# Shared expert of a mixture-of-experts layer: down products taken block by block into kept accumulators, first two blocks inside the attention's tail

**Trace summary.** One profiled execution on the slowest core, in us unless ns is written; L12 is line 12 of the kernel. 1 busy time (PEld: TensorE's weight loads), 2 busy tenths in 40 slices (PEclk: granted clock), 3 DMA queues, 4 the chain that ended last, 5 costly groups with the idle time before them and its releaser, 6 DMA issues.

```text
span 481.9 us, 12506 instructions
## 1 busy us (share of the span) xinstructions
PE 379.2 (79%) x4066; PEld 330.4 (69%) x4067; DVE 322.9 (67%) x987; ACT 189.7 (39%) x570; POOL 204.7 (42%) x313
## 2 busy tenths in 40 slices
PE   4689987999989998997998448687698877888600
PEld 4589975877777787775776338577697777778500
DVE  2999974458977899999999558353555444444347
ACT  3445541235534444453334233142422455555500
POOL 5533314243563655647542314767200154445500
PEclk9999996559978999999599557898988898989955
DMA  7232336755362736466411019422400044324166
GB/s 277 80 97 77 98 75 143 204 103 83 57 136 43 136 81 138 79 111 121 67 57 28 0 57 387 184 64 69 121 2 0 15 126 122 110 82 134 36 182 218
DMA packets 49455, 50.58 MB, mean 105 GB/s; under 512 B 31210, under 2 KB 41198, under 8 KB 49280
## 3 DMA queue, kind: packets, MB, share of 16 engines
q1 hardware_dynamic: 42496, 34.84, 29.5%
q0 software_dynamic: 6912, 15.13, 10.7%
HBM read 23.59 MB, written 15.34 MB: 81 GB/s over the span
## 4 chain that ended last, share of the span: by engine, by line
PE 41%; DVE 27%; issue 14%; POOL 6%; DMA 4%; ACT 4%; SPq 2%; POOLq 0%; DVEq 0%; ACTq 0%
PE bank L1103 25%; PE bank L1187 3%; PE bank L1174 3%; PE bank L1114 3%; DVE att L928 2%; DVE smax L899 2%; PE bank L1257 2%; DVE Sm L906 2%; PE bank L1165 2%; DVE hn L830 2%; DVE h L1093 1%; PE bank L1160 1%; DMA xr<-xt 1%; DVE h L1091 1%; DVE hs_l L1054 1%
## 5 line engine op out<-in xcount | busy, mean ns | idle before, releaser
L606 POOL DMA_INDIRECT picked<-by,bx x40 | 39.2, 981 | 78.1 <-ACT by L779 61.5
L695 ACT ACTIVATE PT<-bank 98x512 f32<-98x512 f32 x64 | 38.0, 593 | 43.2 <-PE bank L1174 42.8
L899 DVE TENSOR_REDUCE smax<-bank 128x8 f32<-128x392 f32 x64 | 35.9, 560 | 28.2 <-PE bank L1165 27.2
L1174 PE MATMUL bank<-cs,Sm 128*98 128x128 f32 x256 | 47.8, 317 | 6.2 <-DVE Sm L906 6.0
L1187 PE MATMUL bank<-vx,PT 98*64 98x64 f32 x1024 | 50.4, 248 | 0.0
L1187 PEld LDWEIGHTS bank<-vx,PT 98*64 98x64 f32 x1024 | 40.9, 157 | 10.4 <-issue 7.3
L600 POOL DMA_INDIRECT slots_x<-hn2x,slot_u x32 | 35.7, 1115 | 18.2 <-issue 9.1
L550 POOL DMA_DIRECT2D vx<-vst x64 | 34.6, 564 | 19.9 <-ACT vst L664 11.5
L506 POOL TENSOR_TENSOR x_l<-xr,x_h 128x588 fp32r<-128x588 f32 x16 | 24.3, 1522 | 33.6 <-ACT x_h L627 32.8
L1070 DVE TENSOR_TENSOR bxT_l<-bank,bxT_h 128x256 fp32r<-128x256 f32 x40 | 17.0, 425 | 30.5 <-ACT bxT_h L762 25.1
L1114 PE MATMUL bank<-wt_h,x_h 128*98 128x256 f32 x96 | 28.2, 294 | 11.6 <-DVE wt_l L789 6.8
(11 more groups left out here) (192 smaller groups left out, 1188.3 us busy)
## 6 DMA issues: line engine op xcount, KB each, us to landing
we_raw<-we SPq DMA_DIRECT2D x12, 512.0 KB, 6.8
slots_x<-pad POOLq DMA_DIRECT2D x8, 642.5 KB, 6.7
bx<-slots_x SPq DMA_DIRECT2D x40, 128.5 KB
xr<-xt SPq DMA_DIRECT2D x16, 294.0 KB, 2.8
Qs<-parts SPq DMA_DIRECT2D x96, 49.0 KB
Ks<-parts SPq DMA_DIRECT2D x96, 49.0 KB
vx<-vst POOLq DMA_DIRECT2D x64, 52.1 KB, 3.1
yt<-picked SPq DMA_DIRECT2D x16, 196.0 KB
```

The costliest lines, as they stand in the source:

```text
L606: G.indirect_dma_start(out=picked, out_offset=bass.IndirectOffsetOnAxis(ap=bx[b % BX][:].bitcast(U32)[:, D:ROW], axis=0), in_=by[b % 4][:] ...
L695: A.activation(PT[b][:].rearrange("p a t -> p (a t)"), bank[2][0:TT, :], ACT.Exp).then_inc(exped, 1)
L899: V.tensor_reduce(smax[b][:], s3, AX.X, ALU.max).then_inc(maxed, 1)
L1174: last = T.transpose(bank[2][0:TT, m * 128:(m + 1) * 128], Sm[b][:, m, :], ident)
```

**Timings so far.**

| | us |
|---|---|
| median of 3 runs | 479.91 |
| lowest and highest of them | 477.45, 481.89 |
| profiled execution, its own time | 483.56 |
| span of the profiled execution, first to last instruction | 481.9 |
| busy: PE / PEld / DVE / ACT / POOL | 379.2 / 330.4 / 322.9 / 189.7 / 204.7 |

**Computes.**

```python
h = tok(x, W, b)                                    # 32 x 49 x 256
h = h + attn(layernorm(h), ...)                     # 16 heads, causal
xt = layernorm(h).reshape(-1, 256)
gates = softmax(xt @ Wg.T)                          # 16 experts
scores, inds = top_k(gates, 2); scores /= scores.sum(-1)
y = sum over the 2 chosen experts of scores * expert(xt)      # hidden size 128
shared = silu(xt @ Ws_gate.T) * (xt @ Ws_up.T) @ Ws_down.T    # hidden size 512
return h + y + sigmoid(xt @ Wsg.T) * shared
```

**Change tried.** The shared expert is written anew around single units.

- TensorE: `shared_in(u, half)` takes gate or up products of one unit into banks 0 to 3. `shared_down(u)` takes the down products of one block for all four token tiles of the chunk, 12 matmuls, into four accumulators in banks 4 and 5 (two in each bank); only the first matmul in each bank starts a new sum, and the sum is kept over the four blocks. The order is in(u), then down(u - 2). Before a chunk's first down product it waits for the sums of the chunk before.
- `attention` gets a kind of step called "end", run in the last round alone. In it TensorE takes in(0) (gate at k = 0, up at k = 2) and in(1) (k = 3), and ACT takes silu(0) and silu(1) at k = 5.
- `count`, the two counting matmuls, stands between gate and up products of unit 3.
- DVE: the products and low parts of units 0 to 3 (`shared_mult`, `shared_lo`) are laid between the steps of the routing; the weights and `sig` (5 small instructions) move behind the product of unit 4. From unit 4 on each unit is product, low part, at every fourth unit the four sums of the chunk before (`shared_acc`), and one split piece of the expert weights.
- ACT: silu, high part, and from unit 4 on one split piece per unit. The two exponentials `ed` and `ez` move behind the high part of unit 3.
- Buffers: two `sgl`; `hs_raw` has a slot for each of the four blocks and lies under `hs_l`, so the low part is made in place. `hs_h`, `hs_l` and `sgl` lie where `hT_h`, `hT_l`, `wa_h` and `wa_l` of the attention were; the routing's small tiles and `bx` follow, then the expert weights.

```diff
...
+            def shared_silu(u):
+                act.wait_ge(sh_g, u + 1)
+                need(act, sh_h, u - 1)
+                A.activation(sgl[u % 2][:], bank[2 * (u % 2)][:, 0:SH], ACT.Silu).then_inc(sh_silu, 1)
+            def early_silu(k):
+                if k == 5:
+                    shared_silu(0)
+                    shared_silu(1)
...
+            for u in range(NU):
+                if u >= 2:
+                    shared_silu(u)
+                shared_hi(u)
+                if u == SB - 1:
+                    act.wait_ge(gate_diff, 1)
+                    A.activation(ed[:], dl[:], ACT.Exp).then_inc(e_exp, 1)
+                    A.activation(ez[:], logits[:, :, E], ACT.Exp, scale=-1.0).then_inc(e_exp, 1)
+                if u >= FIRST_SPLIT:
+                    split_expert(u - FIRST_SPLIT)
...
+            def shared_mult(u):
+                dve.wait_ge(sh_silu, u + 1)
+                dve.wait_ge(sh_u, u + 1)
+                need(dve, sh_dn, u - SB + 1)
+                V.tensor_tensor(hs_raw[:, u % SB, :], sgl[u % 2][:], bank[2 * (u % 2) + 1][:, 0:SH], ALU.mult).then_inc(sh_h, 1)
+            def shared_lo(u):
+                dve.wait_ge(sh_hi, u + 1)
+                V.tensor_tensor(hs_l[:, u % SB, :], hs_raw[:, u % SB, :], hs_h[:, u % SB, :].bitcast(F32), ALU.subtract).then_inc(sh_lo, 1)
+            shared_mult(0)
             for i in range(12, NT):
                 top2(i)
...
             V.tensor_tensor(both[:], oh[:, 0], oh[:, 1], ALU.add).then_inc(chosen, 1)
-            dve.wait_ge(e_exp, 2)
-            link(V.tensor_scalar(ed1[:], ed[:], 1.0, None, ALU.add))
...
+            shared_mult(1)
+            shared_lo(0)
             dve.wait_ge(counted, 1)
...
             link(V.tensor_copy(nblk[:], cnts[:]))
+            shared_lo(1)
...
             link(V.scalar_tensor_tensor(slot2[:], bc(base[:].unsqueeze(2), [TT, E, NT]), float(BLK), slotf[:], ALU.mult, ALU.add))
+            shared_mult(2)
...
             V.tensor_copy(slot_u[:], slotr[:]).then_inc(slots_known, 1)
+            shared_lo(2)
+            shared_mult(3)
...
             link(V.tensor_scalar(eid[:].rearrange("p a b -> p (a b)"), esum[:], float(E - 1), None, ALU.min))
+            shared_lo(3)
...
+            def shared_acc(c):
+                for t in range(4 * c, 4 * c + 4):
+                    dve.wait_ge(sh_dn, SB * c + SB)
+                    V.scalar_tensor_tensor(h_of(t), bank[4 + t % 4 // 2][0:TT, t % 2 * D:t % 2 * D + D], sig[:, t:t + 1], h_of(t),
+                                           ALU.mult, ALU.add).then_inc(sh_acc, 1)
+            shared_mult(SB)
+            dve.wait_ge(e_exp, 2)
+            link(V.tensor_scalar(ed1[:], ed[:], 1.0, None, ALU.add))
...
+            for u in range(SB, NU):
+                if u > SB:
+                    shared_mult(u)
+                shared_lo(u)
+                if u % SB == 1:
+                    shared_acc(u // SB - 1)
+                if u >= FIRST_SPLIT:
+                    split_expert(u - FIRST_SPLIT)
+            shared_acc(NSH - 1)
...
+            def early_shared(k):
+                if k == 0:
+                    pe.wait_ge(wsh_lo, NS)
+                    pe.wait_ge(h2T_lo, 4)
+                    pe.wait_ge(centred, 8 * NCHUNK)
+                    shared_in(0, 0)
+                elif k == 2:
+                    shared_in(0, 1)
+                elif k == 3:
+                    pe.wait_ge(exped, 8 * NCHUNK)
+                    pe.wait_ge(rest1, 4 * NCHUNK)
+                    shared_in(1, 0)
+                    shared_in(1, 1)
...
+            pe.wait_ge(h2T_lo, NT)
+            pe.wait_ge(on_done, 8 * NCHUNK)
+            def shared_down(u):
+                c, b = u // SB, u % SB
+                pe.wait_ge(sh_lo, u + 1)
                 for tt in range(4):
...
+                    if b == 0 and tt % 2 == 0:
+                        need(pe, sh_acc, 4 * c - 2 + tt)
+                    hh, hl = hs_h[:, b, tt * TT:(tt + 1) * TT], hs_l[:, b, tt * TT:(tt + 1) * TT]
+                    wh, wl = (w[:, SGU + b * D:SGU + (b + 1) * D] for w in (wsh_h, wsh_l))
+                    for q, (lhs, rhs) in enumerate(((hh, wh), (hh, wl), (hl, wh))):
+                        last = T.matmul(bank[4 + tt // 2][0:TT, tt % 2 * D:tt % 2 * D + D], lhs, rhs, start=(b == 0 and q == 0 and tt % 2 == 0),
+                                        stop=(b == SB - 1 and q == 2), skip_group_check=True)
+                last.then_inc(sh_dn, 1)
+            for u in range(2, NU + 2):
+                if u < NU:
+                    shared_in(u, 0)
+                    if u == 3:
+                        count()
+                    shared_in(u, 1)
+                shared_down(u - 2)
```

More of the change, by code:

```diff
@@ L175, in build @@
         neglam = ea("neglam", [128, 1])
-        hT_h = ea("hT_h", [128, KD, TOK], F32R)
-        hT_l = ea("hT_l", [128, KD, TOK], F32R)
         vst = ea("vst", [TT, NT, HP, VW])
@@ L222, in build @@
         la = late.take
+        sgl = [la(f"sgl{n}", [128, SH]) for n in range(2)]
+        hs_h = la("hs_h", [128, SB, SH], F32R)
+        hs_raw = Zone(late.at, ceiling).take("hs_raw", [128, SB, SH])
+        hs_l = la("hs_l", [128, SB, SH], F32R)
+        assert late.at <= spent
+        routed = Zone(late.at, ceiling)
+        bx = [la(f"bx{n}", [BLK, ROW]) for n in range(BX)]
+        routed.end = late.at
         we_h = la("we_h", [128, WE], F32R)
@@ L225, in build @@
         we_l = la("we_l", [128, WE], F32R)
-        sgl = la("sgl", [128, SH])
-        hs = la("hs", [128, SH])
-        hs_h = la("hs_h", [128, SB, SH], F32R)
-        hs_l = la("hs_l", [128, SB, SH], F32R)
-        ma = Zone(late.at, ceiling).take
+        ma = routed.take
         ixf = ma("ixf", [TT, TOPK, NT])
@@ L251, in build @@
         ez1 = ma("ez1", [TT, NT])
-        bx = [la(f"bx{n}", [BLK, ROW]) for n in range(BX)]
         ba = Zone(kept.at, shared.at).take
@@ L391, in half @@
                             step(c + 1, m + 8, 1 - cc)
+                    elif kind == "end":
+                        if isinstance(c, int) and c == NCHUNK:
+                            step(k)
                     else:
@@ L727, in post @@
                                  bank[7 - b][0:TT, 0:E + 1], ACT.Copy).then_inc(logit_done, 1)
-            attention(act, ("qk", 2, part_1), ("qk", 1, part_0), ("half", 1, exp_half), ("post", post), ("half", 0, split_shared))
-            act.wait_ge(gate_diff, 1)
-            A.activation(ed[:], dl[:], ACT.Exp).then_inc(e_exp, 1)
-            A.activation(ez[:], logits[:, :, E], ACT.Exp, scale=-1.0).then_inc(e_exp, 1)
+            attention(act, ("qk", 2, part_1), ("qk", 1, part_0), ("half", 1, exp_half), ("post", post), ("half", 0, split_shared),
+                      ("end", early_silu))
             def split_expert(n):
@@ new lines, in _, with count @@
+            attention(pe, ("half", 0, scores), ("half", 1, turn), ("post", post), ("half", 2, weigh), ("qk", 0, qk),
+                      ("end", early_shared))
+            def count():
+                pe.wait_ge(chosen, 1)
+                pe.wait_ge(logit_done, NT)
+                pe.wait_ge(h2T_done, NT)
+                rhs = both[:].rearrange("p e i -> p (e i)")
+                T.matmul(bank[6][0:TT, 0:E * NT], up_bf[0:TT, 0:TT], rhs, start=True, stop=True)
+                T.matmul(bank[7][0:TT, 0:E * NT], one_bf[0:TT, 0:TT], rhs, start=True, stop=True).then_inc(counted, 1)
```

89 lines of the change are left out of this document (21 added, 68 removed).

**Predicted.** TensorE's waits and half clock in the shared stage were taken to bound the kernel. First block from 374.3 to 352.0 saves 22.3 us, taking the profiled 483.56 to 461.3, or 458 us on the runs' median scale; range 452 to 467.

**Effect.** Change in run time: -4.2%.

The changed kernel takes 460.44 us (median of 4 runs, 456.35 to 466.37) where the kernel before, run beside it, took 478.79 (median of 4, 477.45 to 481.89): a ratio of 0.958, 95% interval 0.947 to 0.969. The forecast was 458 in a range of 452 to 467. The profiled execution after took 458.12 us, 456.4 of it span.

The account below looks back on a forecast made before the run.

Parts of the forecast that it names:

- (a): Attention's tail: in(0) and in(1) fill TensorE's idle time; taken as 0, ends -1.4 and +0.5 us (+4 without cover).
- the walk: Shared stage: unit-by-unit timing of DVE and TensorE, from mult(4) at 303.8 to the last shared sums at 348.8 us.
- (b): Routing chain: scan 3.5 us late, chain to `slot_u` 1.0 longer; first `bx` issue 347.8, landed 349.9.
- (c): Activation tables on ACT: weight exponentials between silu(3) and silu(4) cost two more loads of 1.28 us, 1.4 on the path.
- (d): Units 4 to 15: DVE and TensorE level, four units taking 14.35 and 14.2 us; shared sums end at 348.8.
- (e): Shared stage: allowance for clock drops and stalls, 0 to 12 us possible, 3.2 added, giving 352.0.
- R3: Shared stage: TensorE at half clock throughout, ending at 387, 13 us later than before; time 493; chance 0.04.
- (f): Routed blocks and final sum behind the shared stage: untouched, not slowed by just-in-time loads, no change.
- R1: Shared stage: idle and clock loss stay in part, 10 to 12 us instead of 3.2; time 464 to 466; chance 0.2.
- R2: Scatter becomes the gate: routing 7 to 9 us late instead of 4.5; time 458 to 460; chance 0.1.
- R4: Tail: in(0) and in(1) hold up the last transposes, all behind 4 us later; time 462; chance 0.07.
- R5: No change: something behind the first block, such as `picked` round trips, sets the end; 479 us; chance 0.04.

Follow-up runs that it names:

- the second profile: The changed kernel run and profiled once more with no edit; 463.72 us (median of 4).
- e4: Changed kernel with silu(0) and silu(1) behind the two exponentials, so one table load; their products stay in the tail; 461.48 us (median of 4).
- e2: Changed kernel with in(0), in(1) and their silus after the tail instead of inside it; 469.81 us (median of 4).
- e6: Changed kernel with DVE's expert split placed between product and low part, where DVE waits for ACT; 459.43 us (median of 4).
- e7: Changed kernel with the third product of every down left out, and so missing from the output; 464.04 us (one run).
- e10: Changed kernel with the edits of both e6 and e7; 459.07 us (one run).
- e12: Kernel of e3 with GpSimd's scatter held back until the last shared sum; 503.26 us (one run).
- e8: Changed kernel with the edits of e4 and e6, the count ahead of in(2), and DVE's early products and low parts behind the routing links; 459.24 us (median of 4).
- e9: Changed kernel with GpSimd's scatter held back until the last shared sum; 505.80 us (one run).
- e3: Changed kernel with the two counting matmuls between the halves of unit 2 instead of unit 3; 463.22 us (median of 4).
- e1: Changed kernel with a chunk's downs only after all four of its units, as before the change; 465.12 us (median of 4).

**Why the prediction was right, step by step.**

**The sum.** First block 22.3 us earlier was forecast; from the last centred scores on it came 21.8 earlier (20.5 in the second profile). Its moment, 351.2, is 352.5 on the clock of the profile before, in which the last centred scores came 1.3 us later; 352.0 was forecast. The rest of the profile's 25.5 us is outside what the sum covered. The medians of the runs fell by 18.3 us, where 22 was forecast.

**(a) The tail** was costed at nothing and was worth 0 to 0.5 us by its end (`both` done 23.4 us after the last centred scores, 23.8 in the second profile, 23.9 before). Both ends of the estimate happened: the granted clock was 1.00 from 266 to 276 where there was 0.55, and ACT held the last transpose, 3.82 us of wait for `logits` behind a table load and two silus (2.55 in e4, where they come later). In e4, with the products in the tail and the silus not, `both` is done at 22.6: 1.3 us of gain from the products, 0.8 to 1.2 of cost from the silus and their load, where 1.4 and 0.5 were estimated. What the moved work is worth behind the tail, 4 to 5 us by e2, was in the sum, since the walk started with these units done.

**(b) The routing chain.** The scan was 3.6 us later against `both` than before (predicted 3.5) and the chain to `slot_u` 1.0 longer (predicted 1.0). First `bx`: 346.9, 348.2 on the clock of the profile before (predicted 347.8).

**(c) Tables.** Three loads, as taken, and 1.43 us of wait at mult(4), predicted 1.4. The Trainium skill (ScalarE: Activation LUTs, What ACT_TABLE_LOAD costs) counts 2.66 us a switch with a drain; in this trace the first exponential starts 1.29 us after its load does, the silu likewise, and the load itself starts 0.02 us after the high part ahead of it ends: no second piece is seen, so the row's 1.28 decides.

**(d) The pace.** DVE's unit took 3.24 us (3.3 predicted) and four units 14.07 (14.35). That DVE and TensorE are level was the step most open to doubt, and e6, e7 and e10 bear it out: either edit alone left 14.1 to 14.3, both gave 12.9. New waits of 1.4 us at down(1) and 3.0 at down(4) came where the walk had them; at down(2) it was 0.8 where 1.3 was expected. From mult(4) to the last sum the walk has 45.05 us; e4 and e12, without stalls, took 44.9 and 44.1.

**(e) What was added.** 3.2 us for idle, clock and stalls; the kernel after took 48.9 from mult(4), 3.9 over the walk. That the size came near was luck as much as reading: it was a guess between 0 and 12, and from mult(4) on neighbours of this kernel took from 44.1 (e12) to 57.6 (e8). Its make-up was thought to be clock as much as stall, and is mostly stall (of the 5.25 us that it read as one, 3.5 were): the changed kernel without them (e9) took 45.6, with the 3 us wait and a half clock still in it. The half clock came back once, for 3.4 us, behind the one long wait. None followed the waits of 1.25 and 1.40 us, against the fear of R3. The Trainium skill (TensorE: Matmul & The Clock Gate, HAM oscillation) warns of bursts with waits between them; the wait of 3.0 us here agrees with it, the two shorter ones did not drop the clock. Length alone does not tell them apart, though: behind a wait of 1.89 us in e3 the clock fell to half, behind one of 2.89 in e1 it stayed at 1.00.

**(f) The blocks** took 105.2 us from the first transpose, 107.6 before: not longer, as forecast.

**The rivals.** R1 (10 to 12 us of idle and clock in place of 3.2) did not come here, but it did in neighbours: from mult(4) to the last sum e3 took 9.2 us and e8 12.5 over the walk. R2 missed the changed kernel by 2 us, as the sum had it, and decided e4, e6, e7 and e10. R3, R4 and R5 did not come. What was given too much credit is the order on TensorE: without it (e1) the gain was still 19 us of the 21.8 at the first block, measured against a kernel whose stalls e1 does not have.

**What to carry to other kernels.**

When two gates (here the sums and the scatter's landing) lie 2 us apart, an edit that moves one gives nothing; work out both before choosing, and move both. When two engines are level, shortening either changes nothing, and shortening both lets the pace fall until one of them sets it again, here TensorE at 3.08 us a unit with its wait for the sums. Shorter gaps on TensorE pay twice: most of this gain came with TensorE's order left as it was (e1), some 8 of the 19 us there as clock that no longer fell. Accumulators, deeper buffers and the new order of ACT and DVE came together with that; no run tells which of them the shorter gaps need.

**What the runs showed of the hardware.**

ACT stood up to 5.9 us and DVE up to 3.5 us at a time with no releaser in the program, while GpSimd's 32 indirect DMAs ran, at the same units and to 0.05 us the same lengths in two executions of one kernel, and not at all when these were held back (two kernels, one run each). A reordering of instructions elsewhere took the stalls away (e4) or made ACT's longest 5.87 us where it was 2.85 (e3), so a good edit can look bad by them: e3's last sum comes 10 us behind that of e12, where the scatter waits. Neighbouring work in turn stretched an indirect DMA's issue from 0.96 to 1.12 us. In the kernel after, a wait of 3.0 us on TensorE was followed by 3.4 us at half clock, waits of 1.25 and 1.40 us by none; in e3 a wait of 1.89 us was followed by half clock, in e1 one of 2.89 us was not.
